# Edges in two parts: the first part is summed while the second is scattered

## What was changed

The edges are cut into two parts of 125 x 440 and 125 x 360, in `dst` order. Only the first part gets its ranks before the scatters begin; marks, ranks and tables of the second are made between the first three turns of records. The borders of the `dst` windows come from products with marks of each partition's first and last edge, where ScalarE counted signs before; the test whether `dst` is sorted moves to the front. The scatters go in groups of eight chunks. Fifteen turns (`ALONE`) run alone; in the other eleven (`BOTH`) each turn also has eight groups of the weighted sums of part one, each of six chunks in three blocks. The 75 groups of part two follow. In the sums the weight is multiplied on ACT instead of GpSimd, DVE adds to `acc` straight from PSUM instead of GpSimd from a copy, and GpSimd makes the one-hots of part two. The edge blocks are of 256 rows instead of 512.

```diff
-HB, HS = 4, 6
-
+PARTS = 2
+LEN = (440, EC - 440)
+COL = (0, LEN[0])
+EDGES = (EP * LEN[0], EP * LEN[1])
+FROM = (0, EDGES[0])
+
+GA, HA = 8, 4
+BANKS_A = 3
+TURNS_A = -(-(-(-E // P) + NW) // (HA * GA))
+CHUNKS_D = TURNS_A * HA * GA
+AHEAD = HA - 1
+ALONE = -(-(-(-EDGES[0] // P) + NW) // (HA * GA))
+BOTH = TURNS_A - ALONE
...
-QB, GB = 4, 2
+QB, GB, HB, KT = 2, 3, 4, 8
 CB = QB * GB
-GROUPS_B = -(-(-(-E // (P * QB)) + NW) // GB)
-TURNS_B, REST_B = GROUPS_B // HS, GROUPS_B % HS
-assert 3 <= REST_B <= HS - 2
-BLOCKS_S = (GROUPS_B + 2) * GB
-
+TAIL = P * QB
+ROWS = (0, EDGES[0] + TAIL)
+BLOCKS = tuple(-(-n // TAIL) + NW for n in EDGES)
+GROUPS = (BOTH * KT, -(-BLOCKS[1] // GB))
...
+            sp.wait_ge(recs_made, 1)
+            flat_x = rec_x[:, :, :].rearrange("p c f -> p (c f)")
+            sp.dma_start(record_rows(0)[0:FIRST, :], flat_x[0:FIRST, :]).then_inc(first_out, 16)
+            sp.dma_start(record_rows(0)[FIRST:EP, :], flat_x[FIRST:EP, :]).then_inc(recs_out, 16)
+            sp.wait_ge(first_out, 16)
+            load_records(0)
+            load_records(1)
+            sp.wait_ge(recs_out, 16)
+            table_to_dram(1)
+            sp.wait_ge(table_out, 64)
+            load_table(1, tab_i["s"][:, 0:ENTRY[1]], tab_w["s"][:, 0:ENTRY[1]], ENTRY[1])
+            load_records(2)
+            load_records(3)
+            sp.wait_ge(recs_made, 2)
+            sp.dma_start(record_rows(1), rec_y[:, :, :].rearrange("p c f -> p (c f)")).then_inc(recs_out, 16)
+            table_to_dram(2)
+            sp.wait_ge(table_out, 96)
+            load_table(2, tab_i["s"][:, ENTRY[1]:ENTRIES_S], tab_w["s"][:, ENTRY[1]:ENTRIES_S], P * KS[1])
+            table_to_dram(3)
+            sp.wait_ge(table_out, 128)
+            sp.wait_ge(tables, 96)
+            sp.wait_ge(recs_out, 32)
+            with sp.Fori(4, ALONE + 2) as i:
                 load_records(i)
...
+            for j in range(HA):
+                sp.wait_ge(a_sent[j], 16 * GA * ALONE)
 
             def load_rows(i, k):
-                since(sp, b_sum[k], i)
-                o = entries(ENG.SP, "s", 0, (i * HS + k) * GB, GB, E)
+                since(sp, b_sum, (i * KT + k) + 1 - HB)
+                o = entries(ENG.SP, "s", 0, (i * KT + k) * GB, GB, E + PARTS * TAIL - TAIL)
                 for b in range(GB):
-                    sp.dma_start(rows_b[:, k, b, :, :], rows_d[ds(o[b], P * QB), :].rearrange(
-                        "(p q) f -> p q f", q=QB)).then_inc(b_rows[k], 16)
-
-            @turns(sp, TURNS_B)
-            def _(i):
-                for k in range(HS):
+                    sp.dma_start(rows_b[:, k % HB, b, :, :], rows_d[ds(o[b], TAIL), :].rearrange(
+                        "(p q) f -> p q f", q=QB)).then_inc(b_rows[k % HB], 16)
+
+            def both(i, records=True):
+                for k in range(KT):
                     load_rows(i, k)
-            for k in range(REST_B + 2):
-                load_rows(TURNS_B, k)
+                    if records and k % 2:
+                        load_group(ALONE + 2 + i, k // 2)
+            both(0)
+            with sp.Fori(1, BOTH - 2) as i:
+                both(i)
+            both(BOTH - 2, False)
...
+            def one_hot(i, k):
+
+                g = i * KT + k
+                pool.wait_ge(b_rel, g + 1)
+                pool.wait_ge(b_onew, g + 1 - HB)
                 pool.sem_inc(held, 1)
-                for b in range(GB):
-                    if b:
-                        pool.wait_ge(b_half, (i * HS + k) * (GB - 1) + b)
-                        pool.sem_inc(held, 1)
-                    here = acc[:, ds(w[b], 1), :].rearrange("p o c -> p (o c)")
-                    nc.gpsimd.tensor_tensor(here, here, sums_b[:, k % 2, b * ACC:(b + 1) * ACC], ALU.add).then_inc(
-                        b_half if b < GB - 1 else b_added[k % 2], 1)
-
-            def weigh(i, groups=HS):
-                first = isinstance(i, int) and i == 0
-                w = [None] * (3 * GB) + list(windows_of(0, HS - 3)) if first else windows_of(i * HS - 3, groups)
-                for k in range(groups):
-
-                    if k >= 3:
-                        add_sums(i, k - 3, w[k * GB:(k + 1) * GB])
-                    elif not first:
-                        add_sums(i - 1, k + HS - 3, w[k * GB:(k + 1) * GB])
-                    p, n = k % 2, HS // 2 * i + k // 2
-                    slot, used = before2(k, i, HS)
-                    since(pool, b_sum[slot], used)
-                    pool.wait_ge(b_wg[p], n + 1)
-                    pool.sem_inc(held, 1)
-
-                    nc.gpsimd.tensor_scalar(cap_b[:, p, :], wg_b[:, p, :], TOP, None, ALU.min).then_inc(b_cap[p], 1)
-                    pool.wait_ge(b_cap[p], n + 1)
-                    nc.gpsimd.tensor_tensor(onew_b[:, p, :, :], one_a[:, k, :, :],
-                                            cap_b[:, p, :].unsqueeze(2).to_broadcast([P, CB, P]),
-                                            ALU.mult).then_inc(b_onew[k], 1)
-
-            turns(pool, TURNS_B)(weigh)
-            weigh(TURNS_B, REST_B)
-            w = windows_of(GROUPS_B - 3, 3)
-            for k in range(3):
-                add_sums(TURNS_B, REST_B - 3 + k, w[k * GB:(k + 1) * GB])
+                for c in range(CB):
+                    last = nc.gpsimd.tensor_scalar(one_b[:, k % HB, c, :], iota_cb[:, :], rel_b[:, k % 2, c // QB, c % QB:c % QB + 1],
+                                                   None, ALU.is_equal)
+                last.then_inc(p_one, 1)
...
+            link(v.tensor_copy(edge_h[:, 0:2], hi_i[:, 0:LEN[0]:LEN[0] - 1]))
+            link(v.tensor_copy(edge_h[:, 2:4], hi_i[:, COL[1]:EC:LEN[1] - 1]))
+            for t in range(PARTS):
+                link(v.tensor_scalar(below[:, t, :], iota_c[0:EP, 0:NW], edge_h[:, 2 * t + 1:2 * t + 2], None, ALU.is_gt))
+                last = v.scalar_tensor_tensor(sel[:, t, :], iota_c[0:EP, 0:NW], edge_h[:, 2 * t:2 * t + 1], below[:, t, :],
+                                              ALU.is_gt, ALU.subtract)
+            last.then_inc(sel_made, 1)
...
+            def marks(t, windows):
+                for w in windows:
+                    v.tensor_scalar(hot_of(t, w), hi_src[:, cols_of(t)], float(w), None, ALU.is_equal).then_inc(hot_made, 1)
+
+            numbers(0, rec_x)
+            marks(0, range(NW))
+
+            dve.wait_ge(bound_rows, 1)
+            for t in range(PARTS):
+                link(v.tensor_scalar(fallmask[0:NW, 0:LEN[t]], bank[1 + t][0:NW, 0:LEN[t]], limit[:, 0:1], 0.0,
+                                     ALU.is_gt, ALU.add, accum_out=inside[:, t:t + 1]))
+            link(v.tensor_tensor(inside[:, 0:1], inside[:, 0:1], inside[:, 1:2], ALU.add))
+            v.tensor_scalar(diag_c[:, :], ident[0:NW, 0:NW], inside[:, 0:1], None, ALU.mult).then_inc(inside_made, 1)
...
+            dve.wait_ge(starts_sum, 1)
+            link(v.tensor_copy(starts[:, 0:NW], bank[7][:, 0:NW]))
+            link(v.tensor_tensor(tot["dst"][:, :], starts[:, 1:NW + 1], starts[:, 0:NW], ALU.subtract))
+            make_table(0, tot["dst"], P, KD, 0, NW, P, E, 0)
...
+            def mark_turn(i):
+                steps.turn(i, 3 * HA, 3)
+                for j in range(HA):
+                    mark_records(i, j)
+
+            mark_turn(0)
+            numbers(1, rec_y)
+            marks(1, range(LOADED))
+            dve.wait_ge(ints_read, 4)
+            marks(1, range(LOADED, NW))
+            make_table(1, tot["s0"], TAIL, KS[0], KD, NW, -P, EDGES[0], ROWS[0])
+
+            mark_turn(1)
+            places(1, bank[4][0:KB, 0:LEN[1]], bank[7][0:KB, 160:161], bank[7][:, 192:192 + NW])
+            for w in range(NW // 2):
+                keep_rank(1, w)
+
+            mark_turn(2)
+            for w in range(NW // 2, NW):
+                keep_rank(1, w)
+            put_places(1, rec_y)
+            make_table(2, tot["s1"], TAIL, KS[1], KD + KS[0], NW, -P, EDGES[1], ROWS[1])
+            v.tensor_copy(tot["wide"][:, NWC - 1:NWC], tot["dst"][:, NW - 1:NW])
+            link(v.tensor_tensor(tot["wide"][:, 0:NWC - 1], tot["dst"][:, 0:NW - 1:2], tot["dst"][:, 1:NW:2], ALU.add))
+            make_table(3, tot["wide"], P, KC, 0, NWC, WIDE, E, 0)
+            link(v.memset(acc[:, :, :], 0.0))
+
+            with dve.Fori(3, ALONE + 1) as i:
+                mark_turn(i)
+            steps.end(ALONE + 1)
...
+            def cap(i, k):
+
+                p, g = k % 2, i * KT + k
+                dve.wait_ge(b_wg, g + 1)
+                since(dve, b_onew, g - 1)
+                v.tensor_scalar(cap_b[:, p, :], wg_b[:, p, :], TOP, None, ALU.min).then_inc(b_cap, 1)
+
+            def add_sums(i, k):
+
+                g = i * KT + k
+                w = entries(ENG.DVE, "s", 1, g * GB, GB, NW - 1)
+                dve.wait_ge(b_sum, g + 1)
+                since(dve, b_added, g)
+                for b in range(GB):
+                    here = acc[:, ds(w[b], 1), :].rearrange("p o c -> p (o c)")
```

(238 more changed lines are left out.)

933 lines of the change are left out of this document (464 added, 469 removed).

## The computation

```python
h = relu(layernorm(x))
h_i_r = h[src] * cos(theta(relation_embeds[t100])) + c_r        # theta: two dense layers
Wh = h @ W
score = Wh[src] @ a1 + (h_i_r @ W_r) @ a2 + Wh[dst] @ a3
e = exp(-where(score > 0, score, 0.2 * score))
h_local = segment_sum(e[:, None] * Wh[dst], src) / segment_sum(e, src)[:, None]
x = x + elu(h_local)
h = relu(layernorm(x))
msgs = relu(einsum('ni,rio->rno', h, weight)[t8, src] + bias)
x = x + segment_sum(msgs, dst)
```

## Baseline

| | |
|---|---|
| time, median of three runs | 2999.59 us |
| profiled execution | 3000.73 us, span 2999.0 us |
| busy: PE, DVE, ACT, POOL | 56%, 55%, 23%, 69% |
| granted TensorE clock, mean of the span | 0.71 |
| first scatter, last scatter start | 219.7 us, 1278.1 us |
| scatters (POOL) | 832, 806.1 us busy |
| sums by `dst` (last loop) | first add 1974.2 us, last add 2984.1 us |

### Profiler output for the unedited kernel

How to read it: one execution, slowest core, us unless ns; L and a number is a source line. 1 busy time by engine, 2 the same in 40 slices (tenths; PEclk the granted TensorE clock), 3 DMA queues, 4 the chain that set the end, 5 groups by cost and what they waited for, 6 DMA issues and landing times.

```text
span 2999.0 us, 58812 instructions
## 1 busy us (share of the span) xinstructions
PE 1690.4 (56%) x13195; PEld 1404.3 (47%) x13196; DVE 1638.7 (55%) x6729; ACT 689.0 (23%) x1647; POOL 2079.4 (69%) x2253
## 2 busy tenths in 40 slices
PE   3564444444444444368888883945555555555564
PEld 2343333323323333267788782435555555555553
DVE  5752222222222222279999996845656566665654
ACT  5252222222222222244444444700000000000000
POOL 0167777777777777768888883067777777777774
PEclk9685555555555555589999996977777777777776
DMA  3012222222222222144444440732222222222225
GB/s 86 9 31 56 55 55 55 55 53 53 53 53 53 53 53 54 33 131 130 125 127 130 130 127 39 285 74 55 54 55 55 55 55 55 55 55 55 55 55 78
DMA packets 345935, 216.56 MB, mean 72 GB/s; under 512 B 270919, under 2 KB 279447, under 8 KB 345774
## 3 DMA queue, kind: packets, MB, share of 16 engines
q1 hardware_dynamic: 293242, 108.27, 15.0%
q0 software_dynamic: 52656, 107.88, 13.2%
HBM read 131.90 MB, written 87.43 MB: 73 GB/s over the span
## 4 chain that ended last, share of the span: by engine, by line
PE 34%; DVE 28%; issue 18%; DMA 10%; POOL 6%; DVEq 2%; ACT 2%; SPq 1%; POOLq 0%; ACTq 0%
PE bank L1199 32%; DMA rows_d<-area,idx_a 8%; DVE onehots L941 8%; POOL rows_d L607 5%; DVE xs L1027 4%; DVE one_a L931 4%; DVE one_a L912 3%; DVE sc_b L945 3%; DVE onehots L1019 2%; PE bank L1275 2%; ACT area L1117 1%; DMA nexthi<-in_dst 1%; POOL table L565 1%; DVE onehots L813 1%; DVEq L1027 0%
## 5 line engine op out<-in xcount | busy, mean ns | idle before, releaser
L676 POOL DMA_INDIRECT area<-msg_d,rec_c x808 | 762.9, 944 | 381.3 <-issue 241.1
L607 POOL DMA_INDIRECT rows_d<-area,idx_a x832 | 806.1, 969 | 260.6 <-issue 223.1
L1199 PE MATMUL bank<-area,onehots 128*128 128x128 f32 x3232 | 576.8, 356 | 455.2 <-DVE onehots L1019 227.2
L1199 PEld LDWEIGHTS bank<-area,onehots 128*128 128x128 f32 x3232 | 547.5, 266 | 485.1 <-issue 480.2
L1275 PE MATMUL bank<-identb,one_a 128*128 128x128 bf16 x1824 | 203.8, 260 | 629.8 <-DVE one_a L912 524.8
L1199 PE MATMUL bank<-table,oneT_a 128*128 x5448 | 505.0, 244 | 64.9 <-issue 49.4
L1199 PEld LDWEIGHTS bank<-table,oneT_a 128*128 128x128 bf16 x5448 | 406.4, 100 | 166.6 <-issue 111.8
L1027 DVE TENSOR_TENSOR xs<-xs,bank 128x256 f32 x808 | 338.4, 419 | 228.2 <-PE bank L1199 112.7
L1275 PEld LDWEIGHTS bank<-identb,one_a 128*128 128x128 bf16 x1824 | 127.8, 113 | 694.8 <-DVE one_a L912 555.2
L918 DVE COPY area<-rec_a 128x8 f32<-128x8 f32 x208 | 36.1, 174 | 714.1 <-DMA rows_d<-area,idx_a 714.0
L1104 ACT COPY oneT_a<-bank 128x512 bf16<-128x512 bf16 (+1 forms) x332 | 247.6, 746 | 633.0 <-PE bank L1275 633.0
(11 more groups left out here) (206 smaller groups left out, 1364.7 us busy)
## 6 DMA issues: line engine op xcount, KB each, us to landing
area<-rows_d SPq DMA_DIRECT2D x250, 264.0 KB, 2.8
msg_d<-area SPq DMA_DIRECT2D x49, 512.0 KB, 2.6
rec_a<-rec_d SPq DMA_DIRECT2D x832, 2.5 KB, 1.8
rows_d<-area,idx_a POOLq DMA_INDIRECT x832, 2.3
rec_c<-rec_d SPq DMA_DIRECT2D x808, 2.5 KB
area<-msg_d,rec_c POOLq DMA_INDIRECT x808
out_x<-xs SPq DMA_DIRECT2D x1, 3072.0 KB
rec_d<-area POOLq DMA_DIRECT2D x1, 1562.5 KB, 10.4
```

Of the source, the lines that this page charges most:

```text
L607: nc.gpsimd.indirect_dma_start(out=rows_d[0:E, :], out_offset=bass.IndirectOffsetOnAxis(ap=idx_a[:, k, j:j + 1], axis=0), in_=rows_a[:, k, ...
L676: nc.gpsimd.indirect_dma_start(out=msg_c[:, g, j, :], out_offset=None, in_=msg_d[:, :], in_offset=bass.IndirectOffsetOnAxis(ap=rec_c[:, g, ...
L1199: return t_.matmul(o, l, r, start=start, stop=stop)
```

## Forecast, written ahead of the run

GpSimd's scatters were to bound the 15 turns alone, DVE the 11 shared turns: 610 + 540 + 300 + 25 = 1475 us against about 1586. With the earlier start, 3000 - 110 - 40 = 2850 us, 8 in 10 between 2775 and 2930.

## Timing with the edit

New time over old: 1.1431, so slower.

The changed kernel takes 3429.65 us (median of four runs, 3420.12 to 3435.7) against 2999.45 us before: ratio 1.1431, 95% interval 1.1404 to 1.1457. It is 430 us slower; 2850 us were predicted. The profiled execution has a span of 3427.2 us.

The account below looks back on a forecast made before the run.

Parts of the forecast that it names:

- the part alone: Last 75 groups of the sums, behind the scatters: about 4.0 us each, products then scores in one buffer, 300 us.
- the length of a shared turn: Eleven turns of scatters beside 88 groups of sums: DVE asks 44.5 us, with waits 49 us each, 540 us in all.
- The 2.5 us put down for a group's scores: In a shared group, DVE's six scores and their two short steps: about 2.5 us of the group's 4.5 us.
- The strongest case the other way: Shared turns: PE, ACT and DVE wait for each other, over 64 us a turn, kernel 3015 us; slower had chance 0.05.
- The start: Ahead of the scatters: shorter ranks, no counting signs and later tables bring the first scatter from 219.7 to about 180 us.
- The stage of scatters alone: First 15 turns of 32 scatters, run alone at GpSimd's 40.7 us each: 610 us.
- joints: Between the stages: 25 us for joints and for ranks squeezed between the first scatters.

## Review

### Why the prediction was wrong

A gain of 150 us was predicted, and the kernel lost 430: 3429.7 us instead of 2850. The eleven shared turns, in which scatters and weighted sums run together, are most of it, and the part alone, the last 75 groups of the sums behind the scatters, is the rest.

**The main cause: a load held back behind a wait in an in-order queue.** In the shared turns SyncE issued each group of record loads between two row loads, and the record loads wait for `idx_a` of the records whose buffer they take over, which DVE makes only after it has scored a group of the sums. The row loads behind them, needed by ACT ahead of the exponential of the group just scored, came some 9 us later than DVE's mark, and the whole pipeline turned once in 23 to 24 us per pair of groups. With nothing changed but the place of the record loads in SyncE's order, behind the row loads of four more groups, the kernel took 3116.5 us instead of 3429.7, and the shared stage 640 us instead of 959: 313 of the 430 us lost. SyncE's wait for `idx_a`, 503 us before that edit in a window of 930 us, was then zero. The changed kernel itself shows the same: its ninth shared turn took 95.4 us, and its tenth, with the same four groups of records to mark and none to load, 60.9 us. The Trainium skill, "DMA: Bandwidth & Descriptors", section "Anatomy of one DMA — SWDGE (gpsimd) path", says that "DMA engines do not wait on semaphores": the wait is served by the sequencer that issues. The trace agrees, here for loads that SyncE issues: what stood still was SyncE's queue, while the DMA was busy for 0.22 of the stage.

**The step that failed: the length of a shared turn.** The prediction added up DVE's work in a turn, 44.5 us, and allowed 4.5 us of waits, 49 us; the turns took about 87 us on average (959 us for 11). DVE's work was about right, in part by luck: its instructions were busy for 402 us from 790 to 1760 us, 37 us a turn, and the register loads and other instructions of its queue, which the sum did not have and busy time leaves out, bring a turn to about 45 us. (The 2.5 us put down for a group's scores are 2.25 by the scaling given.) The waits were wrong: some 42 us a turn instead of 4.5, and 29 of them (87 less 58) went with the edit to SyncE's order. The order of the other queues was read for PE, ACT and DVE, and never for SyncE, whose program was treated as free. The strongest case the other way, engines waiting for each other until a turn takes over 64 us, was given as unlikely and named PE, ACT and DVE with their single buffers; that can hold only for what was left after the edit, 58 us a turn against 49. Of these 9 us, 2.5 went when DVE also made its cap, the clipping of a group's weights, ahead of the adds to `acc`; the rest was not taken apart. Even 58 us is more than the 41 us of GpSimd's scatters, so they are never the limit again once the turns are shared.

**The part alone was mis-sized too.** A group of six was put at 4.0 us, by products and scores in one buffer of PSUM; it took 6.1 us (458 us against 300). The buffer of the scores was not what held it: ahead of the scores DVE waited for PE for 7.4 us in the whole part, and ahead of the next products PE for DVE's scores for 1.3. GpSimd's one-hots, six of 0.6 us and 3.5 us a group, were missing from the term. With the record loads later and DVE making these one-hots, the groups took 5.5 us. That is the one piece shown; no run accounts for the other 1.5 us between 4.0 and 5.5. The chain of that kernel shows the loop that is left: adds to `acc`, cap, weighting on ACT and weighted products. Other orders, each with the record loads later and GpSimd making the one-hots, gained little: 6.0 us a group with the cap ahead of the adds, 6.0 with ACT making the relative windows ahead of its copy of the turned one-hots, 6.1 with both; with both and DVE's one-hots it was 6.2. Putting the windows first made ACT stand at row loads, 132 us of 420 where it had been 11, which opens a new loop of 12.3 us for two groups while the old ones are cut. The kernel before had no such gaps: its DVE was busy for 504 of 521 us in its sums, so its 4.2 us a group were work.

**PE's clock is part of that length.** In the kernel with the record loads later and DVE's one-hots, the twelve weighted products of a group take 1.62 us where the granted clock was 1.00 (2.4 GHz) and 2.97 us where it was 0.51 (1.2 GHz). Before, PE was busy for 436 of 521 us of the sums at a mean of 0.99; in the changed kernel's part alone it was busy for 306 of 458 us, idle for some 2 us a group, at 0.77. Its weighted products there (window 1770 to 2228 us; busy us, mean ns of one, idle before):

```profile
L1420 PE MATMUL bank<-area,onehots 128*128 128x130 f32 x884 | 181.9, 383 | 16.8 <-ACT onehots L1344 16.6
```

Twelve of 884 in 181.9 us are 2.5 us, against 1.62 at full clock. By this estimate the clock puts up to 0.9 us into a group's 6.1, if all of it lies in the loop; no run isolated it.

**The start was predicted on the right side and too small.** The first scatter came at 145.0 us instead of 219.7; about 180 was expected. The shorter ranks, the missing counting signs and the later tables bring 75 us together, not 40; what each brings was not measured. The stage of scatters alone took 656 us to the first shared one-hot, where 610 us and 25 for joints were put down.

**Sum.** Against the prediction: shared turns +420, part alone +158, scatters alone and joints +20, start -35, together +563 of the 580 us missed. Against the kernel before: -75 at the start, +545 between first and last scatter, -41 behind it. Without the held-back loads the scatters still ended 146 us later than before (1424.0 against 1278.1), and the sums behind them took 42 us less (last add 1915.0), which leaves 104 us in the traces and 114 us in the medians of 3116.5 and 3002.4 us.

What stays open is what else holds the groups alone at 5.5 us and the shared turns at 58. More slots for rows, or another order on PE, were not tried.

### What to carry to other kernels

When two pipelines are laid over each other, write down the order of the DMA-issuing queue like that of any engine, and ask of each load in it which wait stands ahead of it. A load whose wait is served late belongs behind loads that are due early; another queue might serve as well, which was not tried. And a sum of busy times is a floor: the length of a turn is read from its loops, each followed from a buffer set free to the same buffer set free again, with every instruction that stands ahead in an engine's order.

### What the runs showed of the hardware

An issue of a load with register addresses took SyncE 0.52 us from one to the next (0.33 us of it the DMA instruction), so eight record loads held the queue for 4.2 us; a scatter on GpSimd kept its median of 972 ns and its 0.30 us between neighbouring scatters in the shared turns as well as alone. Six one-hots of 128x128 bf16 took GpSimd 0.60 us each, 3.5 us in all, where one instruction on DVE made the same 128x768 in 0.96 us. Twelve products of 128x130 f32 took 1.62 us at a granted clock of 1.00 and 2.97 us at 0.51, and the clock changed between neighbouring groups of the same stage.
